# Cross-attention kernel: weighted values as one block, GpSimd adds key chunks, prologue and tail reordered

### Which function is being tuned?

```python
def _layer_norm(x, gamma, beta):
    mu = jnp.mean(x, axis=-1, keepdims=True)
    var = jnp.mean(jnp.square(x - mu), axis=-1, keepdims=True)
    return (x - mu) * jax.lax.rsqrt(var + LN_EPS) * gamma + beta

scale = HEAD_DIM ** (-0.5)
a = _layer_norm(audio_kv, ln_gamma, ln_beta)
Q = (hidden_states @ Wq.T).reshape(B, Tt, HEADS, HEAD_DIM).transpose(0, 2, 1, 3)
K = (a @ Wk.T).reshape(B, Ta, HEADS, HEAD_DIM).transpose(0, 2, 1, 3)
V = (a @ Wv.T).reshape(B, Ta, HEADS, HEAD_DIM).transpose(0, 2, 1, 3)
scores = jnp.einsum('bhtd,bhsd->bhts', Q, K) * scale
scores = jnp.where(audio_attention_mask[:, None, None, :], scores, jnp.float32(-jnp.inf))
attn = jax.nn.softmax(scores, axis=-1)
out = jnp.einsum('bhts,bhsd->bhtd', attn, V)
out = out.transpose(0, 2, 1, 3).reshape(B, Tt, D) @ Wo.T
return hidden_states + jnp.tanh(gate) * out
```

### What does the change do?

- The weighted values of all four groups stand in one block at the end of each step, right ahead of the sums. The score blocks and the projections of the next batch are placed anew between them, with other accumulator banks.
- GpSimd adds the three key chunks of each group's probabilities into `prob_sums` (two adds of 128x400 a group, steps 0 to 14); the sums' matmuls read this tile, 16 a step in place of 48.
- The context transposes load in two halves, and other loads are in a new order; statistics of the context rows are taken in other steps.
- In the prologue the mean row of the value weights and the split of the centred weights move in each engine's order, and the first standard deviations are transposed in the first key projection.
- In the tail, values, output pieces and the early output projection are in a new order, and one output piece has a bank of its own.

TensorE:

```diff
             def probability_sums(b):
 
                 for g in range(G):
-                    for c in range(SC):
-                        for j in range(HG):
-                            at = slice(HEAD_DIM * j, HEAD_DIM * (j + 1))
-                            last = nc.tensor.matmul(ps_av[at, GT:GT + T], head_rows[0:rows[c], g],
-                                                    probs[0:rows[c], g, c, j * T:(j + 1) * T],
-                                                    start=g == 0 and c == 0, stop=g == G - 1 and c == SC - 1)
+                    pe.wait_ge(added, G * b + g + 1)
+                    for j in range(HG):
+                        at = slice(HEAD_DIM * j, HEAD_DIM * (j + 1))
+                        last = nc.tensor.matmul(ps_av[at, GT:GT + T], head_rows[:, g],
+                                                prob_sums[:, g, j * T:(j + 1) * T],
+                                                start=g == 0, stop=g == G - 1)
                 last.then_inc(av_done, 1)
...
                 scores(b, 0)
+                v_projection(n, 0)
+                scores(b, 1)
                 k_projection(n, 0)
                 k_projection(n, 1)
...
-                scores(b, 1)
-                v_projection(n, 0)
                 scores(b, 2)
+                v_projection(n, 1)
+                scores(b, 3)
                 k_projection(n, 2)
-                scores(b, 3)
-                values(b, 0)
-                values(b, 1)
-                v_projection(n, 1)
                 k_projection(n, 3)
+                v_projection(n, 2)
                 if b == 0:
                     out_bias_sums()
-                v_projection(n, 2)
-                if b == 0:
-                    out_bias_columns()
                 if b >= QB:
                     if b == QB:
                         pe.wait_ge(wo_lo, DC)
                     out_projection(b - QB)
-                values(b, 2)
-                values(b, 3)
+                for g in range(G):
+                    values(b, g)
                 probability_sums(b)
...
-                    elif i == 2 and k == 3:
+                    elif i == QN - 1 and k == 1:
                         weight_mean(1)
-                    elif i == QN - 1 and k == 0:
-                        pe.wait_ge(ident_ready, 2)
-                        std_transpose(0, ps_s[:, 0])
...
             last_values(0)
             last_values(1)
+            early_out(0)
             last_values(2)
-            early_out(0)
+            early_out(1)
             last_values(3)
-            for m in range(1, DC):
+            for m in range(2, DC):
                 early_out(m)
```

GpSimd:

```diff
+            def add_chunks(b, g):
+                if b >= 1 and g == 0:
+                    pool.wait_ge(av_done, b)
+                pool.wait_ge(probs_ready, G * b + g + 1)
+                nc.gpsimd.tensor_tensor(prob_sums[:, g], probs[:, g, 0], probs[:, g, 1], ALU.add
+                                        ).then_inc(partly_added, 1)
+                pool.wait_ge(partly_added, G * b + g + 1)
+                nc.gpsimd.tensor_tensor(prob_sums[:, g], prob_sums[:, g], probs[:, g, 2], ALU.add
+                                        ).then_inc(added, 1)
...
+            for b in range(LAST - 1):
+                row_maximum(b, 0)
+                row_maximum(b, 1)
+                row_maximum(b, 2)
+                add_chunks(b, 0)
+                row_maximum(b, 3)
+                add_chunks(b, 1)
+                add_chunks(b, 2)
+                add_chunks(b, 3)
```

Loads (SyncE) and the order of ScalarE in the prologue:

```diff
-            load_cT(0)
+            load_cT(0, 0)
+            load_cT(0, 1)
+            load_xT(3)
             load_ctx(2)
-            load_xT(3)
...
-                for k in range(DC - 1):
-                    split_xT(i, k)
-                    if i == QN - 1 and k == 1:
-                        keep_part(1)
+                split_xT(i, 0)
+                if i == QN - 1:
+                    split_centred_hi(0, 0)
+                    split_centred_hi(0, 1)
+                split_xT(i, 1)
+                if i == QN - 1:
+                    keep_part(1)
+                    split_centred_hi(0, 2)
+                    split_centred_hi(0, 3)
+                split_xT(i, 2)
```

VectorE in a step:

```diff
                 column_maximum(b, 0)
-                keep_k(n, 0)
-                keep_k(n, 1)
+                keep_nT_lo(b + 2, 0)
+                keep_nT_lo(b + 2, 1)
                 shift(b, 0)
                 column_maximum(b, 1)
                 if b >= 1:
                     scale_attn(b - 1)
+                keep_k(n, 0)
                 shift(b, 1)
+                keep_k(n, 1)
                 column_maximum(b, 2)
-                keep_k(n, 2)
-                keep_nT_lo(b + 2, 0)
-                keep_nT_lo(b + 2, 1)
+                keep_nT_lo(b + 2, 2)
+                keep_nT_lo(b + 2, 3)
                 shift(b, 2)
                 column_maximum(b, 3)
-                keep_nT_lo(b + 2, 2)
-                keep_nT_lo(b + 2, 3)
...
-                shift(b, 3)
-                keep_k(n, 3)
...
+                keep_k(n, 2)
+                keep_k(n, 3)
+                shift(b, 3)
```

More of the change, by code:

```diff
@@ L155, in k_bank @@
         def k_bank(b, g):
-            return ps_s[:, g] if b == 0 else ps_w[:, (0, 1, 0, 2)[g]]
+            return ps_s[:, g] if b == 0 else ps_w[:, g % 2]
         def v_bank(b, c):
-            return ps_w[:, c] if b == 0 else ps_w[:, 2 - c]
+            if b == 0:
+                return ps_w[:, c]
+            return ps_w[:, 1 if b == LAST and c == 1 else 2]
         last_banks = [ps_av[:], ps_w[:, 2], ps_w[:, 0], ps_w[:, 1]]
@@ L297, in _ @@
             load_ctx(4)
+            load_cT(1, 0)
+            load_cT(1, 1)
             write_std(0)
@@ L300, in _ @@
             spread_std(1)
-            load_cT(1)
-            load_cT(2)
-            next_ctx = 5
+            load_cT(2, 0)
+            load_cT(2, 1)
+            load_ctx(5)
+            load_ctx(6)
+            next_ctx = 7
             for b in range(B):
@@ L308, in _ @@
                     spread_recips(b - 1)
+                if b + 3 < B:
+                    load_cT(b + 3, 0)
+                if b == QB - 1:
+                    sp.wait_ge(ob_ready, 1)
+                if b >= QB - 1 and b - QB + 1 < PIECES:
+                    load_x(b - QB + 1)
                 for i, (_, _, at) in enumerate(NORM_GROUPS):
@@ L411, in _ @@
                         pe.wait_ge(maskT_kept, 1)
-                        nc.tensor.matmul(count_bank[:, 0:SC * B], ones[:], maskT[:].rearrange("p c b -> p (c b)"),
+                        nc.tensor.matmul(count_bank[:, 0:SC * B], ones[:], maskT.rearrange("p c b -> p (c b)"),
                                          start=True, stop=True).then_inc(count_in_psum, 1)
@@ L443, in k_projection @@
                         pe.wait_ge(out_ready, b - QB - 1)
[L444 to L447, removed]
+                elif g == 1:
+                    pe.wait_ge(k_kept, G * b)
+                else:
+                    pe.wait_ge(k_kept, G * b + g - 1)
                 for k in range(DC):
@@ L461, in v_projection @@
                 elif c == 0:
-                    pe.wait_ge(k_kept, G * b if b < LAST else G * B)
+                    pe.wait_ge(nT_lo, DC * (b + 1))
+                    pe.wait_ge(v_kept, SC * b)
+                elif b == LAST and c == 1:
+                    pe.wait_ge(k_kept, G * B)
+                elif b == LAST:
+                    pe.wait_ge(v_kept, SC * b + 1)
                 else:
-                    pe.wait_ge(k_kept, G * b + c + 1)
+                    pe.wait_ge(v_kept, SC * b + c)
                 for k in range(DC):
@@ L592, in _ @@
                 k_projection(0, g)
+                if g == 1:
+                    pe.wait_ge(ident_ready, 2)
+                    pe.wait_ge(q_kept, G * QN)
+                    std_transpose(0, ps_av)
             for c in range(SC):
@@ L644, in _ @@
             scores(LAST, 1)
-            values(b, 2)
-            v_projection(LAST, 2)
-            values(b, 3)
+            for g in range(G):
+                values(b, g)
             probability_sums(b)
@@ L767, in _ @@
                     keep_part(0)
[L768 to L772, removed]
-                keep_nT_hi(0, k)
[L774 to L777, removed]
+            for k in range(DC):
+                keep_nT_hi(0, k)
+            keep_q(QN - 1, 0)
+            split_centred_hi(1, 0)
+            keep_q(QN - 1, 1)
+            split_centred_hi(1, 1)
+            keep_q(QN - 1, 2)
+            keep_q(QN - 1, 3)
+            split_centred_hi(1, 2)
+            keep_std(0, ps_av)
+            split_centred_hi(1, 3)
             act.wait_ge(mask_bias_ready, 1)
@@ L793, in _ @@
                 keep_scores(b, 0)
-                for k in range(DC):
-                    keep_nT_hi(b + 2, k)
+                keep_nT_hi(b + 2, 0)
+                keep_nT_hi(b + 2, 1)
+                keep_v(n, 0)
+                keep_scores(b, 1)
```

(96 more changed lines are left out.)

118 lines of the change are left out of this document (56 added, 62 removed).

### What does the profiler show before the change?

The page is one execution under the profiler, slowest core; times in us unless marked ns, Lnnn a source line. Parts: engine busy times, 40 slices in busy tenths (PEclk is TensorE's granted clock), DMA queues, the critical chain, the costliest instruction groups (busy, mean ns, idle before and its releaser), DMA issues.

```text
span 524.5 us, 14758 instructions
## 1 busy us (share of the span) xinstructions
PE 493.9 (94%) x6461; PEld 428.3 (82%) x6461; DVE 353.2 (67%) x627; ACT 289.5 (55%) x453; POOL 95.8 (18%) x71
## 2 busy tenths in 40 slices
PE   8985999989999998899989998999999989998978
PEld 7965988878887887788878887888888878896768
DVE  5468327977798777596948486777575675755563
ACT  4506357464847474646546484748383846546630
POOL 0000003121313131222213120313131222212310
PEclk9996999999999999999999999999999999998989
DMA  8990210333242404225140503021212142010012
GB/s 264 326 315 7 87 58 1 117 91 120 62 134 74 134 19 126 55 67 172 58 122 7 163 18 109 17 90 37 88 38 88 38 135 67 2 54 1 3 53 64
DMA packets 32505, 45.67 MB, mean 87 GB/s; under 512 B 6264, under 2 KB 24616, under 8 KB 32440
## 3 DMA queue, kind: packets, MB, share of 16 engines
q1 hardware_dynamic: 32440, 44.72, 28.2%
HBM read 40.63 MB, written 4.07 MB: 85 GB/s over the span
## 4 chain that ended last, share of the span: by engine, by line
PE 56%; DVE 19%; DMA 12%; issue 4%; POOL 4%; SPq 3%; ACT 2%; POOLq 0%; DVEq 0%
PE ps_w L347 13%; PE ps_w L348 11%; PE ps_w L349 11%; PE ps_s L483 6%; DVE probs L1031 5%; PE ps_av L503 4%; DMA ctx_sb<-in_ctx 4%; PE ps_av L514 4%; POOL maxima L863 4%; DVE stats L874 3%; DMA std_bc<-std_scratch 3%; DVE maxima L1026 2%; DVE maxima L1022 2%; DMA out_columns_dram<-x_all 2%; DVE kT L1016 2%
## 5 line engine op out<-in xcount | busy, mean ns | idle before, releaser
L863 POOL PARTITION_ALL_REDUCE maxima<-maxima x64 | 94.8, 1481 | 387.3 <-DVE maxima L1026 387.3
L723 ACT ACTIVATE probs<-ps_s,key_all 128x400 f32<-128x400 f32 x180 | 110.1, 681 | 32.8 <-PE ps_s L483 31.1
L730 ACT ACTIVATE probs<-probs 128x1200 f32<-128x1200 f32 x60 | 72.4, 1207 | 62.3 <-DVE probs L1031 62.3
L1031 DVE TENSOR_TENSOR probs<-probs,maxima 128x1200 f32<-128x1200 f32 x60 | 84.2, 1403 | 21.4 <-POOL maxima L863 21.4
L483 PEld LDWEIGHTS ps_s<-q_sb,kT 32*128 32x128 f32 x1536 | 49.2, 185 | 17.9 <-issue 11.8
L483 PE MATMUL ps_s<-q_sb,kT 32*128 32x100 f32 x1536 | 59.9, 283 | 2.0 <-ACT probs L723 1.5
L1016 DVE SCALAR_TENSOR_TENSOR kT<-std_bc,kv_bias,ps_w 128x361 f32<-128x361 f32 x60 | 35.0, 588 | 20.2 <-PE ps_w L349 15.6
L1022 DVE TENSOR_TENSOR maxima<-probs 128x400 f32<-128x400 f32 x60 | 34.0, 567 | 21.1 <-ACT probs L723 21.1
L347 PE MATMUL ps_w<-wqh,wkh 128*128 128x362 f32 x128 | 43.5, 340 | 1.0 <-issue 1.0
L739 ACT COPY attn_all<-ps_av 128x500 f32<-128x500 f32 x15 | 8.6, 576 | 61.4 <-PE ps_av L514 61.4
L349 PE MATMUL ps_w<-wqh,wkl 128*128 128x362 f32 x128 | 42.0, 328 | 0.3 <-issue 0.3
(11 more groups left out here) (166 smaller groups left out, 958.8 us busy)
## 6 DMA issues: line engine op xcount, KB each, us to landing
cT<-in_ctxT SPq DMA_DIRECT2D x16, 722.0 KB, 4.4
ctx_sb<-in_ctx SPq DMA_DIRECT2D x16, 512.0 KB, 4.1
ctx_sb<-in_ctx SPq DMA_DIRECT2D x16, 210.0 KB, 4.9
std_bc<-std_scratch SPq DMA_DIRECT2D x16, 192.0 KB, 4.7
recip_bc<-recip_scratch SPq DMA_DIRECT2D x60, 50.0 KB, 2.0
v_all<-in_xT SPq DMA_DIRECT2D x3, 800.0 KB, 11.4
x_all<-in_xT SPq DMA_DIRECT2D x12, 200.0 KB, 3.9
out_columns_dram<-x_all SPq DMA_DIRECT2D x12, 200.0 KB, 3.0
```

The costliest lines, as they stand in the source:

```text
L723: nc.scalar.activation(probs_of(b)[:, g, c].rearrange("p (j t) -> p j t", j=HG), ps_s[:, :, c * T:(c + 1) * T], ACT.Identity, bias=key_all ...
L730: nc.scalar.activation(probs_of(b)[:, g], probs_of(b)[:, g], ACT.Exp, scale=scale).then_inc(probs_ready, 1)
L863: nc.gpsimd.partition_all_reduce(rowmax[:, g % 2], colmax[:, g % 2], P, bass.bass_isa.ReduceOp.max).then_inc(rowmax_ready, 1)
L1031: nc.vector.tensor_tensor(probs_of(b)[:, g], probs_of(b)[:, g], rowmax[:, g % 2:g % 2 + 1].to_broadcast([P, SC, GT]), ALU.subtract).then_i ...
```

### What were the times without the change?

| | |
|---|---|
| median of 3 runs | 526.51 us |
| the profiled execution's own time | 526.22 us |
| its span | 524.5 us |
| TensorE matmuls busy (PE) | 493.9 us, 94% |
| TensorE weight loads (PEld) | 428.3 us, 82% |
| VectorE (DVE) | 353.2 us, 67% |
| ScalarE (ACT) | 289.5 us, 55% |
| GpSimd (POOL) | 95.8 us, 18% |
| busy from 205 to 235 us: PE, DVE, ACT, POOL | 28.56, 20.29, 15.94, 5.89 us |
| busy from 355 to 385 us: PE, DVE, ACT, POOL | 30.00, 18.77, 17.52, 7.41 us |
| PE busy and granted clock, 25 to 50 us | 17.32 us, 0.80 |
| the same, 50 to 85 us | 35.00 us, 1.00 |
| the same, 500 to 525 us | 18.32 us, 0.91 |

### What was predicted before the run?

TensorE, busy 494 of 524.5 us, was taken as the bound: 526.5 less 22 (sums), 6 (prologue) and 3 (tail) gives 495.5, plus 1.5 us for new waits makes 497 us, range 483 to 513.

### Did it help?

New time over old: 1.735, so slower.

The changed kernel takes 917.5 us (median of 4 runs, 914.57 to 918.7) against 528.59 us for the kernel before (525.08 to 531.99): a ratio of 1.735, with a 95% interval of 1.721 to 1.749. That is 389 us more.

What follows compares the result with a forecast made beforehand.

Steps and rivals of the forecast that it cites:

- adds of 1 us or less fit in that: After a step's last scores: GpSimd's last adds end at about 11 us, within TensorE's 9 to 11 us of other work.
- the strongest way to the other side: Adds take 1.5 us or more, end near 14 us; TensorE waits 2.6 us in each of 15 steps, 39 us: 534 us.
- TensorE gives up 22 us of sums: Sums of each step: keeping a third of the 96 matmul records saves 1.5 us a step, 22 us in 15 steps.
- Prologue 6 us and tail 3 us: Run's start and end: matmuls moved later and waits filled with other work save 6 us and 3 us.
- The wait of 7.7 us on the copy behind a load: Prologue: TensorE waits for a ScalarE copy queued behind a load; filling this wait was counted within the 6 us.
- the fall of the granted clock to 0.80: Granted clock from 25 to 50 us; some of it won back was counted within the prologue's 6 us.
- VectorE and GpSimd slow each other: Part of the way to 534 us: contention helps make each GpSimd add take 1.5 us or more.

### Why was the prediction wrong?

**The main cause.** GpSimd loses 6.7 to 10.2 us (7.1 to 8.0 on average in each of four kernels) each time it goes from an all-reduce to an add, and 5.7 to 6.6 us each time it goes back, with its inputs ready; the change makes it change kind four times in each of 15 steps, on the chain maximum, all-reduce, shift, exponential, values. With the new order but without the adds the kernel took 506.1 us, 25 us less than the kernel before; one add of two columns a step, which no engine reads, put between two of its all-reduces made that 673.7 us. With the all-reduces replaced by GpSimd copies and everything else left, the changed kernel took 523.3 us in place of 917.5. With two changes of kind a step in place of four it took 745.2 us. And with the adds alone put into the old order the kernel before went from 530.2 to 895.4 us. In one step of the changed kernel the first all-reduce starts 7.4 us after its input and the last one 13.5 us, and the last sums stand some 10 us behind the last values: 31 us, less what the slack takes, against 27.4 us a step that separate 917.5 us from the 506.1 us of the order alone. That sum is rough: it leaves out the lower clock, which comes on top.

**The step that failed** is "adds of 1 us or less fit in that", where "that" is the 9 to 11 us of other work that TensorE has in a step behind its last scores: the prediction priced the new work by the duration of one add, and the strongest way to the other side by a longer add. The duration was right, 1.03 us. What stands between two instructions of different kinds was left out of both, and so the whole sum and the range of 483 to 513 us had no term for it. It cost 411 us: 917.5 us with the adds on GpSimd, 506.1 us without them. The profile before had a gap of that size once: in its timeline GpSimd's first all-reduce, which stands right behind another kind of instruction, has 10.1 us of idle time with "issue" as the releaser, although its input is a tile of ones that TensorE had waited only 1.0 us for at the start. It is also the first all-reduce of that kernel, so this row alone couldn't tell a price paid once from one paid at each change; it was reason enough for a term. I read GpSimd only by the row of its 64 all-reduces in a line, among which nothing changes.

```profile
9.62 0.28 POOL L847 TENSOR_SCALAR_AFFINE_SELECT ident<-ident 128x128 f32<-128x128 f32 x1 [8.70 <-issue]
20.01 0.37 POOL L854 PARTITION_ALL_REDUCE maxima<-ones  x1 [10.10 <-issue]
```

The Trainium skill, GPSIMD Engine Reference, section "Instruction dispatch", says that the first call to a freshly loaded kernel of GpSimd (a routine that its cores run) pays a load of about 6 us and that no instruction of the profile shows it. The traces agree in size with the way back (5.7 to 6.6 us) and in that nothing is shown; that the price recurs at each change of kind, and is 6.7 to 10.2 us towards the add, is the runs' finding. Whether code is moved in those gaps stays open: the reordered kernel moved 32761 DMA packets, 65 of them in its two instruction queues, and exactly as many with the tiny add in it, so no DMA packet of the profile goes with its 30 changes of kind.

**TensorE gives up 22 us of sums.** Half right. Its busy time for the sums fell from 33.9 to 19.2 us where VectorE did the adds, so 15 us rather than 22: the 32 records of a step take 0.87 us in one go, but mostly they stand in two or three pieces with waits between, 1.1 to 1.3 us. Even without any change of kind neither of the two placements tried had the saving: TensorE then waits 31.6 us for adds on VectorE (537.6 us, 31 us slower than with no adds at all), or 25.2 us for adds on GpSimd (with copies for all-reduces, 523.3 us, 17 us slower). The last adds follow the last exponential, and TensorE had only the values left to do meanwhile. I had put their end at about 11 us after the last scores and TensorE's need at 9 to 11, and called it a fit; it missed in all 15 steps with copies and adds on GpSimd, by 0.6 to 2.5 us in 14 of them and 5.8 us in the last, and in 12 of 15 with adds on VectorE. That is nearer to the way to the other side that I had put at 39 us of waits.

**Prologue 6 us and tail 3 us.** Right in direction, and too small. The new order of all steps, without the adds, took 24.7 us off (506.1 against 530.9): by the spans of the two traces 9.2 us before the first scores, 6.3 us in the first 14 steps, for which I had nothing, and 4.5 us in the last step and the tail. The spans of the two traces differ by 19.9 us; most of the rest is that the kernel before ran in 526.2 us in its trace and in 530.9 us beside this run. The wait of 7.7 us on the copy behind a load did go, and with it the fall of the granted clock to 0.80.

**VectorE and GpSimd slow each other.** True, but small, and not the cause. In the changed kernel the adds take 1.03 us and the shift 1.41 us, since VectorE mostly stands idle. Where both are busy, in the run with copies for all-reduces, the adds take 1.20 and 1.52 us and the shift 1.71 us on average, and every shift that took over 1.6 us stood beside an add. The Trainium skill, GPSIMD Engine Reference, section "Key points", names VectorE instructions with two SBUF inputs among those that contend with GpSimd; the shift, with two SBUF inputs, agrees.

**The clock made the loss larger.** The changed kernel's TensorE has fewer matmuls, but 558 us busy in place of 494: right after a long wait the value projection's matmuls start 0.43 us apart, at 1.2 GHz, and later 0.22 us. The mean granted clock is 0.76. It falls as the waits grow: 0.995 with the new order and no adds (506 us), 0.957 with copies for all-reduces (523 us), 0.883 with the tiny add (674 us), 0.832 with two changes of kind a step (745 us).

### What carries over to other kernels?

Before giving an engine a second kind of work, look in the trace for one place where it already goes from the one kind to the other, and multiply the idle time there by the number of changes; an instruction's own duration doesn't hold it. One such place can be a price of first use, so test it: one tiny instruction that nobody reads, put in each step, tells what the change of kind costs. If GpSimd's all-reduce is on a short chain, leave nothing else to GpSimd, not even an add of two columns. And when a change has several parts, price each for itself: here one part was worth 25 us by itself and was buried under another, and the two together were worse than their sum.

### What did the runs show of the hardware?

- Going from an all-reduce to a tensor add on GpSimd takes 6.7 to 10.2 us, and going back 5.7 to 6.6 us, although add follows add in about 0.1 us and an all-reduce behind another starts 0.2 to 0.3 us after its input, with few exceptions of 0.6 us. The price isn't hidden behind a wait for data: all-reduces behind an add whose input came late start 6.0 to 8.1 us after that input.
- Going between adds and copies costs nothing of the kind: 30 adds behind a copy have gaps of 0.07 to 0.09 us, and a copy behind an add starts 0.15 to 0.16 us after its late input. Only the first add of that run, three copies after an all-reduce, has a gap of 8.3 us.
- A GpSimd add of 128x400 takes 1.03 us beside an idle VectorE and up to 2.27 us beside a busy one; VectorE's shift takes 1.40 us alone and up to 2.26 us beside an add.
